# Token embedding, attention and experts on one core: packed routing weights and a reordered head

### Which function is being tuned?

```python
# tokenizer: 16 images, 36 patches of 768 each, embedded to 256
z = _layernorm(patches, ln1_g, ln1_b)
z = jnp.einsum('bnp,pe->bne', z, W_proj) + b_proj
z = _layernorm(z, ln2_g, ln2_b)
h = jnp.concatenate([cls, z], axis=1) + pos_emb        # 37 tokens
h = jnp.concatenate([h, txt], axis=1)                  # + 77 = 114 tokens, 256 wide

# attention on x = _layernorm(h): 16 heads of 16, latents of 128
c_kv = x @ W_dkv.T
q_lat = jnp.einsum('bqhd,hdl->bhql', (x @ W_dq.T @ W_uq.T).reshape(B, T, nh, hs), k_eff)
attn = softmax(where(causal, jnp.einsum('bhql,bkl->bhqk', q_lat, c_kv) / sqrt(hs), -inf))
y = jnp.einsum('bhql,hld->bqhd', jnp.einsum('bhqk,bkl->bhql', attn, c_kv), v_eff)
h = h + y

# experts on x = _layernorm(h): 8 experts, 256 -> 256 -> 256
inh = jax.nn.sigmoid(x @ Wr / temperature)
w = exp(-abs(inh - GOLDEN_CENTER) / 0.1) * in_zone     # or the best two where no expert is in the zone
out = h + sum_e( w[e] * ((silu(x @ Wg[e]) * (x @ Wu[e])) @ Wd[e]) )
```

### What does the change do?

The routing weights' high and low parts are put side by side in one tile (`wrs`), so that one pass over the high part of x and one over its low part give 16 columns; VectorE adds the two halves after they are transposed back, and the temperature goes into the exponential's scale. The second transposition of routing weights is called between the two halves of expert 7's first product. In the head, ScalarE makes `pn` and `wg` ahead of the mask tiles, SyncE issues the position rows ahead of the fourth patch tile and the attention weights, ScalarE issues one of the first three token rows, GpSimd waits for the second z before it subtracts for `attw_l`, the first keys are split over two banks and two engines, and VectorE's list is reordered.

```diff
         nt3 = sb(ctx, "newton3", [T, 2, NI])
         wr_raw = sb(ctx, "wr_raw", [128, KT, NE])
-        wrh = sb(ctx, "wrh", [128, KT, 128], F32R)
-        wrl = sb(ctx, "wrl", [128, KT, 128], F32R)
+        wrs = sb(ctx, "wrs", [128, KT, 128], F32R)
+        wrh, wrl = wrs[:, :, 0:NE], wrs[:, :, NE:2 * NE]
         temp = sb(ctx, "temp", [128, 2])
         power = sb(ctx, "power", [128, 1])
-        lgT = sb(ctx, "lgT", [NE, TC])
+        lgT = sb(ctx, "lgT", [2 * NE, TC])
         rt = sb(ctx, "rt", [T, 10, NI * NE])
...
             sp.dma_start(rows[:, :, :].rearrange("p a c -> p (a c)"), by_row.partition_broadcast(TW)).then_inc(rows_in, 16)
             sp.dma_start(cls[0:1, 0:2, :].rearrange("p a c -> p (a c)"), first_token).then_inc(cls_in, 16)
-            for t in range(1, 4):
-                patches_in(t)
-            sp.dma_start(raw[:, :], attn_weights).then_inc(attw_in, 16)
+            patches_in(1)
+            patches_in(2)
             for i in range(TILE):
                 sp.dma_start(pos[i * NPATCH:(i + 1) * NPATCH, :], pos_emb[0, 1:, :]).then_inc(pos_in, 16)
+            patches_in(3)
+            sp.dma_start(raw[:, :], attn_weights).then_inc(attw_in, 16)
 
...
                 sp.wait_ge(emb_ready, t + 1)
                 for m, i in enumerate(images(t)):
+                    if i == 1:
+                        continue
                     sp.dma_start(h[1:1 + NPATCH, i:i + 1, :],
...
 
             pool.memset(mv[:, :, :], 1.0).then_inc(mv_set, 1)
-            pool.memset(wrh[:, :, :].bitcast(F32), 0.0).then_inc(wr_cleared, 1)
-            pool.memset(wrl[:, :, :].bitcast(F32), 0.0).then_inc(wr_cleared, 1)
+            pool.memset(wrs[:, :, :].bitcast(F32), 0.0).then_inc(wr_cleared, 1)
             pool.memset(ident[:, :], 1.0).then_inc(ones_set, 1)
...
             embeddings(0)
             pool.wait_ge(attw3_hi, 3)
+            pool.wait_ge(z_ready, 2)
             pool.tensor_tensor(attw_l[:, 0:2 * C], raw[:, 0:2 * C], attw_h[:, 0:2 * C].bitcast(F32),
...
                 norm(zn[t % 2][0:w, :], z[0:w, t, :], rstd, offset, Z_COL[t]).then_inc(zn_ready, 1)
 
+            act.wait_ge(mean_ready, 1)
+            act.activation(pn[:, :], praw[:, 0, :], ACT.Identity, bias=offset[0:TW, 0:1]).then_inc(pn_ready, 1)
+            patches_out(0)
+            act.wait_ge(column_in, 16)
+            act.wait_ge(wproj_in, 16)
+            for k in range(PT):
+                act.activation(wg[:, k, :], wproj[:, k, :], ACT.Identity, scale=column[:, k:k + 1]).then_inc(wg_ready, 1)
             act.wait_ge(ident_ready, 4)
...
                 act.copy(causal[strip(i), :], triangle[0][strip(i), strip(i)]).then_inc(unit_set, 1)
                 act.copy(causal_t[strip(i), :], triangle[1][strip(i), strip(i)]).then_inc(unit_set, 1)
-            act.wait_ge(mean_ready, 1)
-            act.activation(pn[:, :], praw[:, 0, :], ACT.Identity, bias=offset[0:TW, 0:1]).then_inc(pn_ready, 1)
-            patches_out(0)
-            act.wait_ge(column_in, 16)
-            act.wait_ge(wproj_in, 16)
-            for k in range(PT):
-                act.activation(wg[:, k, :], wproj[:, k, :], ACT.Identity, scale=column[:, k:k + 1]).then_inc(wg_ready, 1)
             patches_out(1)
             act.wait_ge(blocks_ps, 1)
             act.copy(keys[:, :], trans[:, 0:T]).then_inc(blocks_ready, 1)
+            act.wait_ge(crow_ps, 1)
+            act.copy(crow[:, :], proj_b[0:TW, 0:C]).then_inc(crow_ready, 1)
+            embeddings_normalised(0)
             act.wait_ge(attw_in, 16)
             act.copy(attw_h[:, 0:2 * C], raw[:, 0:2 * C]).then_inc(attw3_hi, 1)
             for a in range(2):
                 act.copy(by_strips(attw_h, AQ, a), in_order(raw_uqT, a)).then_inc(attw3_hi, 1)
-            act.wait_ge(crow_ps, 1)
-            act.copy(crow[:, :], proj_b[0:TW, 0:C]).then_inc(crow_ready, 1)
-            embeddings_normalised(0)
             patches_out(2)
+            act.wait_ge(emb_ready, 1)
+            act.dma_start(h[1:1 + NPATCH, 1:2, :], emb[0][NPATCH:2 * NPATCH, :].unsqueeze(1)).then_inc(emb_put[0], 16)
             act.wait_ge(aT_ps, 1)
...
                 if g == 0:
                     act.wait_ge(halves_set, 2)
+                    for a in range(2):
+                        act.activation(head_keys[0][:, a, 0, :], proj_b[:, 0:TG], ACT.Identity,
+                                       scale=halves[:, a:a + 1]).then_inc(first_keys, 1)
+                    return
                 for a in range(2):
...
                 act.wait_ge(lgT_ps, c + 1)
                 after(act, lg_ps, c)
-                act.copy(lgT[:, :], proj_b[0:NE, 0:TC]).then_inc(lgT_ready, 1)
+                act.copy(lgT[:, :], proj_b[0:2 * NE, 0:TC]).then_inc(lgT_ready, 1)
 
             def inhibition_exp(r):
                 act.wait_ge(lg_ready, r + 1)
                 at = ROUTED_ROWS[r]
-                act.activation(rt[:, 1, at], rt[:, 0, at], ACT.Exp, scale=-1.0).then_inc(route_exp, 1)
+                act.activation(rt[:, 1, at], rt[:, 0, at], ACT.Exp, scale=temp[0:T, 1:2]).then_inc(route_exp, 1)
 
...
             high_x(2)
             act.wait_ge(wr_in, 32)
-            act.wait_ge(wr_cleared, 2)
-            act.copy(wrh[:, :, 0:NE], wr_raw[:, :, :]).then_inc(wrh_ready, 1)
+            act.wait_ge(wr_cleared, 1)
+            act.copy(wrh, wr_raw[:, :, :]).then_inc(wrh_ready, 1)
 
...
             def logits(r):
                 dve.wait_ge(lg_ps, ROUTED[r].stop // 4)
-                dve.tensor_scalar(grid(r, 0), routing_bank(r)[0:T, ROUTED_ROWS[r]], temp[0:T, 1:2], None, ALU.mult).then_inc(lg_ready, 1)
+                at = ROUTED_ROWS[r]
+                parts = routing_bank(r)[0:T, 2 * at.start:2 * at.stop].rearrange("p (i a e) -> p i a e", a=2, e=NE)
+                step.then(dve.tensor_copy(by_image(r, 1), parts[:, :, 1, :]))
+                dve.tensor_tensor(by_image(r, 0), parts[:, :, 0, :], by_image(r, 1), ALU.add).then_inc(lg_ready, 1)
 
...
             low_x(0)
             embedding_moments(2)
+            low_latents(0)
             tokens_in(1)
             token_moments(3, 6)
             seeds(3)
-            low_latents(0)
             embedded(3)
             queries_out(0)
+            dve.wait_ge(halves_set, 2)
+            dve.wait_ge(qk_ps, 2)
+            for a in range(2):
+                dve.tensor_scalar(head_keys[0][:, a, 1, :], trans[:, TG:2 * TG], halves[:, a:a + 1], None,
+                                  ALU.mult).then_inc(first_keys, 1)
+            embedded(4)
             embedding_moments(3)
-            embedded(4)
-            patch_moments(5)
-            seeds(4)
             dve.wait_ge(tiles_set, 4 + BLOCKS - 1)
...
             maximum(1)
             low_latents(1)
+            patch_moments(5)
+            seeds(4)
             maxima_out(1)
...
                 if n == 2:
                     embedding_moments(5)
-                    dve.wait_ge(wr_cleared, 2)
+                    dve.wait_ge(wr_cleared, 1)
                     dve.wait_ge(wrh_ready, 1)
-                    dve.tensor_tensor(wrl[:, :, 0:NE], wr_raw[:, :, :], wrh[:, :, 0:NE].bitcast(F32),
-                                      ALU.subtract).then_inc(wr_ready, 1)
+                    dve.tensor_tensor(wrl, wr_raw[:, :, :], wrh.bitcast(F32), ALU.subtract).then_inc(wr_ready, 1)
                     step.then(dve.reciprocal(temp[:, 1:2], temp[:, 0:1]))
+                    step.then(dve.tensor_scalar(temp[:, 1:2], temp[:, 1:2], -1.0, None, ALU.mult))
                 if n in (5, 9):
...
                 pe.wait_ge(xn_ready, 2 * g + 2)
                 if g == 1:
-                    pe.wait_ge(keys_ready, 2)
+                    pe.wait_ge(first_keys, 4)
                 else:
...
                 else:
                     after(pe, v_ready, g)
+                if g == 0 and s == 1:
+                    pe.wait_ge(xl_ready, 1)
                 for k in range(2):
                     at = (AQ, AK)[s] + k * 128
-                    last = three_pass(pe, qk_bank(s)[:, k * TG:(k + 1) * TG], attw_h[:, at:at + 128], attw_l[:, at:at + 128],
+                    ps = trans if g == 0 and s == 1 and k == 1 else qk_bank(s)
+                    last = three_pass(pe, ps[:, k * TG:(k + 1) * TG], attw_h[:, at:at + 128], attw_l[:, at:at + 128],
                                       cdh[g % 2][:, 1 - s, :], cdl[g % 2][:, 1 - s, :], True, True)
                 last.then_inc(qk_ps, 1)
 
+            def keys_of_pair(g):
+
+                if g == 0:
+                    pe.wait_ge(first_keys, 4)
+                else:
+                    pe.wait_ge(keys_ready, 2 * g)
+
             def project_v(g):
-                pe.wait_ge(keys_ready, 2 * g + 2)
+                keys_of_pair(g)
                 if g == 0:
...
                     pe.wait_ge(sg_ready, 1)
                 if c == 0:
-                    pe.wait_ge(keys_ready, 2 * (G - 2))
+                    keys_of_pair(G - 3)
                 if c == 2:
```

(18 more changed lines are left out.)

### What did one profiled run look like?

How to read it: one execution, slowest core, us unless ns; L and a number is a source line. 1 busy time by engine, 2 the same in 40 slices (tenths; PEclk the granted TensorE clock), 3 DMA queues, 4 the chain that set the end, 5 groups by cost and what they waited for, 6 DMA issues and landing times.

```text
span 420.2 us, 9071 instructions
## 1 busy us (share of the span) xinstructions
PE 386.6 (92%) x3612; PEld 336.4 (80%) x3612; DVE 249.5 (59%) x534; ACT 186.4 (44%) x318; POOL 154.4 (37%) x218
## 2 busy tenths in 40 slices
PE   2997988899998779999989999999999999999993
PEld 1776766787787667989978899989999999999982
DVE  4688767778767883568783354664444444444351
ACT  5534446657856555457522274323322233232230
POOL 3272215465254413656353132323324233332330
PEclk9999999999999999999999999999999999999998
DMA  7841000020221122231202021102221112021001
GB/s 201 220 127 61 12 3 16 14 76 3 78 76 38 43 78 47 46 97 44 101 0 47 22 64 49 32 17 46 46 67 24 44 22 46 22 68 45 23 2 44
DMA packets 14210, 22.21 MB, mean 53 GB/s; under 512 B 1887, under 2 KB 12331, under 8 KB 14040
## 3 DMA queue, kind: packets, MB, share of 16 engines
q1 hardware_dynamic: 14168, 21.63, 18.9%
HBM read 19.09 MB, written 1.93 MB: 50 GB/s over the span
## 4 chain that ended last, share of the span: by engine, by line
PE 72%; DVE 13%; ACT 7%; issue 4%; POOL 2%; POOLq 0%; DVEq 0%; ACTq 0%
PE ring L91 12%; PE ring L92 12%; PE ring L93 12%; PE proj_a L91 4%; PE proj_a L93 4%; PE proj_a L92 4%; ACT probs L772 3%; PE trans L91 3%; DVE mx L1083 3%; PE trans L92 3%; PE trans L93 3%; PE ring L1559 2%; PE psY L1572 2%; PE ring L1529 2%; DVE stats L945 1%
## 5 line engine op out<-in xcount | busy, mean ns | idle before, releaser
L662 POOL TENSOR_TENSOR hf<-sg,wu 128x456 f32<-128x456 f32 x64 | 74.6, 1172 | 145.1 <-DVE wu L1305 105.2
L91 PE MATMUL ring<-x2h,expert_w_hi 128*128 128x456 f32 x252 | 93.0, 369 | 0.4 <-DVE wu L1305 0.4
L92 PE MATMUL ring<-x2h,expert_w_lo 128*128 128x456 f32 x252 | 92.9, 368 | 0.0
L93 PE MATMUL ring<-x2l,expert_w_hi 128*128 128x456 f32 x252 | 92.3, 366 | 0.0
L1305 DVE TENSOR_TENSOR wu<-ring,wb 128x456 f32<-128x456 f32 x63 | 39.3, 631 | 79.1 <-PE ring L93 74.4
L888 ACT ACTIVATE sg<-ring 128x456 f32<-128x456 f32 x63 | 34.5, 551 | 107.5 <-PE ring L93 107.5
L1312 DVE TENSOR_TENSOR hl<-hf,hh 128x456 fp32r<-128x456 f32 x64 | 54.3, 853 | 25.5 <-ACT hh L895 23.2
L895 ACT CAST hh<-hf 128x456 fp32r<-128x456 f32 x64 | 36.2, 572 | 36.6 <-POOL hf L662 36.6
L91 PEld LDWEIGHTS ring<-x2h,expert_w_hi 128*128 128x128 f32 x252 | 47.3, 188 | 5.3 <-issue 0.5
L93 PEld LDWEIGHTS ring<-x2l,expert_w_hi 128*128 128x128 f32 x252 | 47.2, 187 | 4.8
L92 PEld LDWEIGHTS ring<-x2h,expert_w_lo 128*128 128x128 f32 x252 | 47.3, 188 | 4.4
(11 more groups left out here) (252 smaller groups left out, 693.8 us busy)
## 6 DMA issues: line engine op xcount, KB each, us to landing
wb<-routing_rows SPq DMA_DIRECT2D x32, 228.0 KB, 3.1
stage<-in_expert_weights SPq DMA_DIRECT2D x8, 768.0 KB, 4.3
out_tokens<-res SPq DMA_DIRECT2D x8, 228.0 KB
praw<-in_patches SPq DMA_DIRECT2D x5, 324.0 KB
h<-in_txt SPq DMA_DIRECT2D x2, 616.0 KB
raw<-in_attn_weights SPq DMA_DIRECT2D x1, 1024.0 KB, 14.1
wproj<-in_W_proj SPq DMA_DIRECT2D x1, 768.0 KB, 7.3
h<-emb SPq DMA_DIRECT2D x16, 36.0 KB
```

What stands on the lines that cost most here:

```text
L91: pe.matmul(out, whi, xhi, start=first, stop=False)
L92: pe.matmul(out, wlo, xhi, start=False, stop=False)
L93: return pe.matmul(out, whi, xlo, start=False, stop=last)
L662: pool.tensor_tensor(hf[m][:, :], sg[m][:, :], wu[m][:, :], ALU.mult).then_inc(hf_ready, 1)
```

### How fast was the old version?

| | before |
|---|---|
| median of 3 runs (lowest to highest) | 422.77 us (422.52 to 423.39) |
| the profiled execution's own time | 421.92 us |
| its span | 420.2 us |
| mean granted TensorE clock | 0.997 |
| TensorE matmul busy, whole span | 386.6 us (92%) |
| VectorE, ScalarE, GpSimd busy | 249.5, 186.4, 154.4 us |
| TensorE busy from 0 to 20 us | 11.82 us |
| TensorE busy from 20 to 60 us | 35.81 us of 40 |
| TensorE busy from 60 to 120 and from 120 to 185 us | 54.35 of 60, 58.10 of 65 us |
| TensorE busy from 240 to 420 us | 172.86 us of 180 |
| `attw_l` on GpSimd, first three instructions | 22.43 to 24.72 us |
| `pn` on ScalarE | starts at 7.61 us, lasts 0.94 |
| the mean that it reads, on VectorE | from 5.36 us |
| third and fourth `shift` on VectorE | 0.48 and 0.47 us |
| first scores on TensorE; first maximum on VectorE | from 41.23; from 42.98 us |

### Did it help?

About level: a run takes 0.34% more time than it did.

The change made the kernel slightly slower. It took 424.23 us (median of 6 runs, 423.18 to 424.65) against 422.54 us before (6 runs, 422.28 to 423.39): ratio 1.0034, 95% interval 1.0019 to 1.0049. The profiled execution took 424.08 us, with a span of 422.3 us (420.2 before) and a mean granted TensorE clock of 0.988 (0.997 before).

A forecast was written before the change was run, and what follows sets the result against it. Bound by a chain through VectorE before the first maximum, by TensorE from 185 us on. From 422.8 us, 1.4 for routing and 0.6 net for the head came off: 420.8 us, range 419.3 to 422.3.

The forecast's parts named there:

- The loss by the first maximum: Head, VectorE's order: statistics and seeds behind cdl hold back queries, split keys win some back; 0.8 us lost, 0.6 gained net.
- The first `xn`: Head: chain to the first xn about 1.4 us shorter, from the shift, GpSimd's subtraction and the earlier pn.
- The step on `shift`: Head: shift's 2.25 us, elsewhere 0.48, came from running beside GpSimd's attw_l; about 1.4 us off the chain to xn.
- The earlier `pn`: Head, ScalarE: pn gains 0.8 us, but VectorE then waits for patches from DMA; counted at 0.2 us.
- Splitting the first keys over two engines: Head: wins back 0.4 us of ScalarE's 1.17, though VectorE's part queues behind the queries.
- Routing: Four chunks each lose two of six matmuls: 1.65 us of TensorE time, the attention chunk at about half; 1.4 us gained.
- Moving the second transposition of weights: Behind half of expert 7: brings little, as the next gate matmul waits until 216.77 for VectorE's wu anyway.
- The patch moments moved behind the second maximum: VectorE behind the second maximum: they fit its idle time there; no cost in the sum.
- The slower outcome that the prediction named: First queries and keys 2.5 us later, first weighted sums another 1 us, routing only 1.2: 424.0 us; slower had chance 0.06.

### Why was the prediction wrong?

It forecast 420.8 us, a gain of 2 us; the kernel took 424.23 against 422.54 us before, slower by 0.34%.

The main cause is one moved call: VectorE computes the first `cdl` (the low part of the latents) ahead of the statistics of three tokens and the seeds of their scales, and so waits 1.78 us for `cdh` with these still to do. With that call alone put back, the changed kernel took 421.56 us (ratio to before 0.9972, 0.9955 to 0.9988); with that call alone moved in the kernel before, it took 425.37 us (ratio 1.0058). From the first `xn` to the first exponentials it was 18.71 us before, 21.33 after the change, 18.74 with the call put back and 21.35 with it alone moved.

Two steps of the forecast failed by about the same amount. It had the first exponentials 0.6 us earlier (1.4 gained up to the first `xn`, 0.8 lost behind it); they came 2.77 us later. Of these 3.37 us, 1.55 were lost up to the first `xn` and 1.82 behind it.

- **The loss by the first maximum was put at 0.8 us; behind it nothing more was to be lost. This is the step that made a slower kernel out of a faster one.** The first maximum did start only 0.55 us later. But its transpose waits in TensorE's list behind the transposes of the second pair of `xn` and an embedding product. The late seeds (39.49 instead of 37.13 us) moved these transposes from 42.44 to 43.91 us, and the two groups ran at half clock: they took 1.02 instead of 0.61 and 3.07 instead of 1.92 us. The transpose of the maximum came 2.76 us later, and the first exponentials 2.77 us later.
- **The clock was not in the sum at all.** The granted clock was 1.00 around 44 us before and 0.50 after. With idle products in TensorE's 2.15 us gap, and nothing else changed, it stayed at 1.00 and the kernel took 422.64 us (ratio to before 0.9999, 0.9982 to 1.0016; the change alone 1.0034). From the first `xn` to the first exponentials that kernel needed 19.76 us instead of 21.33: 1.57 of the order's 21.33 - 18.71 = 2.62 us are the clock, the other 1.05 us the late second pair of `xn`. The Trainium skill, TensorE: Matmul & The Clock Gate, Part 1, says that the engine has two levels, 2.4 and 1.2 GHz, and falls back to the lower when idle. The traces agree, with 1.00 and 0.50 as the only levels held over a whole microsecond of that stretch.
- **The first `xn` was to come 1.4 us earlier; it came 0.15 us later.** The step on `shift` was right: with GpSimd's subtraction held back, `shift` took 0.61 instead of 2.25 us and the second z started at 23.07 instead of 24.43. The Trainium skill, GPSIMD Engine Reference, section 8 (Key points), says that GpSimd shares its SBUF interfaces with VectorE and contends with VectorE instructions that have two SBUF inputs; the traces agree: `shift`, with two such inputs, took 2.25 and 2.50 us in the two profiles where the subtraction ran beside it and 0.59 to 0.62 in the four where it did not, while the statistics of a patch tile, with one, took 1.02 us beside the same subtraction. The path was wrong: a DMA stood right behind it. VectorE waited 1.30 us for the first tokens to land in `h`, and their source `emb` was written on GpSimd from 22.03 us, no earlier than before (21.75), as it comes from the first z and not from `shift`. That wait was hidden before, and the prediction did not have it.
- **The earlier `pn` was counted at 0.2 us.** `pn` started at 5.53 instead of 7.61 us and brought nothing: TensorE then waited 1.2 us for the projection weights' DMA. The first embedding product started 0.71 us earlier but ended at 13.85 instead of 13.39 us, and the first z came at 16.57 instead of 16.10. What stretched the product is not shown.
- **Splitting the first keys over two engines was to win 0.4 us back.** In the new order it did not: the first scores came 9.84 us behind the first `xn` with the split keys, and 9.16 in the kernel before with the order alone moved. VectorE's part stood behind the queries, as the prediction had it. The first exponentials came at the same distance in both (21.33 and 21.35 us).
- **Routing was counted at 1.4 us.** By the two profiles it gave 0.42 in attention and 0.8 from expert 7 to the end, and nothing in the second chunk, where VectorE's routing chain holds TensorE up in front of expert 7. Together that is 0.42 + 0.8 = 1.2 us, less the 0.1 us that the path to expert 7 got longer. The kernel with the one call put back bears this out: it took 0.28% less than before (0.12 to 0.45%), though its first exponentials came no earlier (51.13 and 50.87 us), and from them to the end its profile is 1.06 us shorter. But the packed routing alone, in the kernel before, took 423.42 us (ratio 1.0009, 0.9986 to 1.0032) and gained nothing in the timed runs; its profile has the 0.42 and 0.8 us, loses 0.32 on the way to expert 7, and has a stretch at half clock that cost 0.91. So about 1.1 us is what the profiles show, and why the packed routing alone did not bring it in the timed runs stays open.
- **Moving the second transposition of weights was put at little; that held.** The wait for the weights (1.00 us) turned into one for `wu` (2.14 us). From image 15's exponentials to expert 7 it is 56.38 us with the transposition moved and 56.59 with the packed routing alone, 0.2 us.
- **The patch moments moved behind the second maximum were to cost nothing;** that held: from the first exponentials to those of image 8 the two profiles differ by 0.05 us.
- **The slower outcome that the prediction named, 424.0 us, lies near the measured time by luck.** It had the first queries and keys 2.5 us later and another 1 us lost in front of the first weighted sums. The first scores came 0.89 us later, and from the first exponentials to the first weighted sums it was 4.80 us before and 4.81 after. The late seeds did harm, but ahead of the first maximum's transpose, and through the clock.

### What carries over to other kernels?

When work on an in-order engine is moved behind a wait, follow everything that it feeds, not only the chain at hand: here the seeds had more time than the queries on paper, but their product stood in front of the maximum in another engine's list. When TensorE's waits get longer or closer together, price the matmuls behind them at both clock levels: here the halved clock behind waits of 2.15 and 0.51 us cost another 1.57 us. And before a faster instruction is counted, look for the DMA whose wait it uncovers.

### What did the runs show that was not expected?

The clock fell after short waits. In the head it fell behind 2.15 us idle, 1.3 us of small score matmuls and 0.51 us idle; and behind 1.47 us, the same matmuls and 1.24 us. It stayed up behind 1.42 us (before), 1.14 us (call put back) and behind 0.26 and 0.62 us (gap filled), in each case the waits around the same matmuls. The timed runs repeat this: none of the 6 runs of the change and of the 6 with the order alone moved had a mean granted clock above 0.995, against 17 of 27 before, 4 of 10 with the gap filled and 4 of 10 with the call put back. The length of a wait did not settle it elsewhere: behind the wait for `wu` in front of expert 7 the clock fell in one profile (2.13 us, gap filled) and stayed at 1.00 in two (2.14 us after the change, 2.13 with the call put back).

The landing of the first tokens in `h` follows the writing of `emb`. The statistics that wait for it started at 27.55 us after the change, at 27.93 with the call put back and at 29.07 with the order alone moved; SyncE issued the first of these DMAs at 22.78, 22.87 and 24.69 us, so from issue to use it was 4.8, 5.1 and 4.4 us. So an earlier `emb`, and not an earlier `shift`, is what to try for them; no run here did.
